# A transformer block on eight cores: projection and attention in one block of instructions, direct copies of unit 0's operands

### Which function is being tuned?

```python
x = x + attention(layernorm(x), W_q, W_k, W_v, W_o, b_o)      # 16 heads of 16, causal, S = 2048, D = 256
x = x + ffn(layernorm(x))                                     # W_exp, 10 butterfly stages, gelu, 10 stages, W_con
x = x + time_mix(layernorm(x))                                # scan with decay, Wv, Wr, Wo
x = x + ffn(layernorm(x))

def attention(x, ...):
    q, k, v = heads(x @ W_q), heads(x @ W_k), heads(x @ W_v)
    scores = where(causal, -inf, q @ k.T) / sqrt(16)
    return merge(softmax(scores) @ v) @ W_o + b_o
```

### What was edited?

- Projection and attention stand in one block of instructions, with no barrier between them; the engines wait for each other's data. The 20 idle products behind the projection become 12.
- The operands of unit 0 are copied from the SBUF tile of the parts straight to the operand tiles; the columns of W_q and W_k are put in another order, so that unit 0 has partitions 0 to 31. The DRAM tensors take only the other 96 partitions. The tile of parts is not written anew before both its stores and its copies are done.
- In the projection the next block is turned between the second and the third product of a block, and no longer ahead of them; VectorE's and ScalarE's orders follow. Inputs are loaded later, the masks are made earlier.
- The products of GpSimd that compose the paths of the matrices, and its wait for the parts, move into the lead. Some steps of the lead move.
- The product that writes a mask of 128 rows becomes four of 32 rows each, in column tiles; each begins at its own first column.

```diff
--- before.py
+++ after.py
@@ -25,7 +25,7 @@
 NBLK = BATCH * BPS
 POSTS = NBLK // 2
 EPS = 1e-5
-GAP_FILL = 20
+GAP_FILL = 12
 LEAD_WARM = (0,), (0, 1)
 WARM_UNTIL = 10
 
@@ -284,39 +284,76 @@
         pool.tensor_tensor(out, out, k.high_product[which][:, a:b + 1:b - a], ALU.add).then_inc(k.high_done[which], 1)
 
 
+def low_paths(k, pool, which):
+
+    for m in range(1, LOW):
+        here = k.paths[:, which, :, path_columns(m)].rearrange("p t (r j) -> p t r j", r=2)
+        earlier = k.paths[:, which, :, path_columns(m - 1)]
+        if m == 1:
+            pool.wait_ge(k.paths_loaded[which], 16)
+        else:
+            pool.wait_ge(k.path_step, which * (LOW - 1) + m - 1)
+        pool.tensor_tensor(here, here, earlier.unsqueeze(2).broadcast_to([P, HT, 2, 2 ** m]), ALU.mult)\
+            .then_inc(k.path_step, 1)
+
+
 UP_STAGES = list(range(LOW, STAGES))
 DOWN_STAGES = UP_STAGES[::-1]
 
 
-def project_phase(nc, k, w):
+def weight_columns(k, half, c):
+
+    pairs = []
+    for at in (0, D):
+        pairs.append((k.w_half[half][:, c, at:at + D].rearrange("q (p u x) -> q u p x", p=2, x=2 * HD),
+                      k.w_raw[:, c, at:at + D].rearrange("q (u p x) -> q u p x", p=2, x=2 * HD)))
+    return pairs + [(k.w_half[half][:, c, 2 * D:], k.w_raw[:, c, 2 * D:])]
+
+
+def direct_copy(k, eng, j, i):
+
+    dst, which, p = ((k.q_op, 0, Q_PART), (k.k_op, CT, K_PART))[i % 2]
+    i, par = i // 4, i // 2 % 2
+    eng.dma_start(dst[0][par * HALF + i:par * HALF + PROD:len(p), :, j * BLK:(j + 1) * BLK].bitcast(F32),
+                  k.part[par * HD:(par + 1) * HD, j % 2, p[i], which:which + CT].bitcast(F32))\
+        .then_inc(k.first_loaded[j], 16)
+
+
+def store_parts(k, eng, b, j):
+
+    z = j % 2
+    for m in range(2 * CT):
+        dst = k.q_parts if m < CT else k.k_parts
+        eng.dma_start(dst[b * CT + m % CT, :, 2 * HD:, j * BLK:(j + 1) * BLK].rearrange("i r s -> r i s"),
+                      k.part[2 * HD:, z, :, m, :].bitcast(F32)).then_inc(k.parts_stored[z], 16)
+
+
+def project_phase(nc, k, w, block, all_sems):
...
-        part = sb("a_parts", [P, 2, 2, 2 * CT, BLK], F32R)
+        part = k.part = sb("a_parts", [P, 2, 2, 2 * CT, BLK], F32R)
...
-        block = ctx.enter_context(nc.Block())
...
+            def late_inputs(j):
+
+                if 1 <= j < 3:
+                    sp.dma_start(k.paths[:, j - 1], w.path_weights[:, j - 1]).then_inc(k.paths_loaded[j - 1], 16)
+                if j == 1:
+                    for dst, i in ((k.row_bias[:, 0], 0), (k.row_bias[:, 1], 1), (k.bias_rest, 2)):
+                        sp.dma_start(dst, w.rows[0, i].unsqueeze(0).broadcast_to([P, D])).then_inc(rows_loaded, 16)
 
             def store(b, j):
                 t = b * BPS + j
-                z = j % 2
                 sp.wait_ge(part1, 4 * t + 4)
                 apart(sp)
                 sp.wait_ge(part2, 4 * t + 4)
                 apart(sp)
-                for m in range(2 * CT):
-                    dst = k.q_parts if m < CT else k.k_parts
-                    sp.dma_start(dst[b * CT + m % CT, :, :, j * BLK:(j + 1) * BLK].rearrange("i r s -> r i s"),
-                                 part[:, z, :, m, :].bitcast(F32)).then_inc(stored[z], 16)
+                store_parts(k, sp, b, j)
+                for i in range(ST.PIECES):
+                    direct_copy(k, sp, j, i)
 
             def load(b, j):
...
             def body(b, j):
                 if not (b == BATCH - 1 and j >= BPS - 2):
                     load(b, j + 2) if j + 2 < BPS else load(b + 1, j + 2 - BPS)
-                if (b, j) == (0, 0):
-                    late_inputs()
+                late_inputs(j)
                 if (b, j) != (0, 0):
                     if j:
                         store(b, j - 1)
                     else:
                         store(b - 1, BPS - 1)
-                if j >= 2:
-                    first_unit(k, sp, j - 2)
             sequences(sp, body)
-            store(BATCH - 1, BPS - 1)
 
         @block.gpsimd
         def _(pool):
...
             pool.memset(k.minus_half[:], -0.5).then_inc(made, 1)
+            masks()
...
-                if (b, j) == (0, 1):
-                    masks()
-                if j < 2:
-                    low_paths(j)
-                if j == 2:
+                if j == 3:
                     pool.wait_ge(rows_loaded, 3 * 16)
                     pool.tensor_tensor(k.row_bias[:, 1], k.row_bias[:, 1], k.bias_rest, ALU.add).then_inc(rows_added, 1)
                     pool.wait_ge(rows_added, 1)
             sequences(pool, body)
-            pool.wait_ge(path_step, 2 * (LOW - 1))
...
         def _(dve):
@@ -438,6 +454,7 @@
                     if m == 0 and t >= 2:
 
                         dve.wait_ge(stored[z], 16 * 2 * CT * (b * (BPS // 2) + j // 2))
+                        dve.wait_ge(k.first_loaded[j - 2], 16 * ST.PIECES)
                     dve.tensor_tensor(part[:, z, 1, m], p_qk[:, m], part[:, z, 0, m], ALU.subtract)\
                         .then_inc(part2, 1)
 
@@ -452,14 +469,15 @@
             k.norm_of_input(dve, 0, 0)
             for c in range(CT):
                 dve.wait_ge(k.w_high, c + 1)
-                dve.tensor_tensor(k.w_half[1][:, c], k.w_raw[:, c], k.w_half[0][:, c], ALU.subtract).then_inc(k.w_low, 1)
+                for (out, raw), (high, _) in zip(weight_columns(k, 1, c), weight_columns(k, 0, c)):
+                    ins = dve.tensor_tensor(out, raw, high, ALU.subtract)
+                ins.then_inc(k.w_low, 1)
             low_half_of_turned(0, 0)
             k.statistics_of_input(dve, 0, 1)
             k.norm_of_input(dve, 0, 1)
 
             def body(b, j):
-                if (b, j) == (0, 0):
-                    second_part(b, j, 0, 2 * CT)
+                second_part(b, j, 0, CT)
                 if not is_last(b, j):
                     low_half_of_turned(b, j + 1) if j + 1 < BPS else low_half_of_turned(b + 1, 0)
                 ahead = (b, j + 2) if j + 2 < BPS else (b + 1, j + 2 - BPS)
@@ -467,12 +485,9 @@
                     ahead = None
                 if ahead:
                     k.statistics_of_input(dve, *ahead)
-                if (b, j) != (0, 0):
-                    second_part(b, j, 0, CT)
+                second_part(b, j, CT, 2 * CT)
                 if ahead:
                     k.norm_of_input(dve, *ahead)
-                if (b, j) != (0, 0):
-                    second_part(b, j, CT, 2 * CT)
                 if j < HIGH:
                     wait(dve, k.high_done[1], PAIRS * j)
                     second_products(k, dve, k.down_x, j, DOWN_STAGES[j])
...
-                act.activation(k.w_half[0][:, c], k.w_raw[:, c], ACT.Copy).then_inc(k.w_high, 1)
+                for out, raw in weight_columns(k, 0, c):
+                    ins = act.activation(out, raw, ACT.Copy)
+                ins.then_inc(k.w_high, 1)
...
             def body(b, j):
                 t = b * BPS + j
                 z = j % 2
-                if t and not is_last(b, j):
-                    turn(b, j + 1) if j + 1 < BPS else turn(b + 1, 0)
                 for m in range(2 * CT):
+                    if m == CT and not is_last(b, j):
+                        turn(b, j + 1) if j + 1 < BPS else turn(b + 1, 0)
                     act.wait_ge(qk_done, 4 * t + m + 1)
                     if m == 0 and t >= 2:
                         act.wait_ge(stored[z], 16 * 2 * CT * (b * (BPS // 2) + j // 2))
+                        act.wait_ge(k.first_loaded[j - 2], 16 * ST.PIECES)
                     act.activation(part[:, z, 0, m], p_qk[:, m], ACT.Copy).then_inc(part1, 1)
-                if not t:
-                    turn(b, j + 1)
                 act.wait_ge(v_done, t + 1)
...
             def body(b, j):
                 t = b * BPS + j
                 z = j % 2
-                if t and not is_last(b, j):
-                    turn(b, j + 1) if j + 1 < BPS else turn(b + 1, 0)
                 pe.wait_ge(xt_low, CT * (t + 1))
                 for m in range(2 * CT):
+                    if m == CT and not is_last(b, j):
+                        turn(b, j + 1) if j + 1 < BPS else turn(b + 1, 0)
                     if t:
                         pe.wait_ge(part2, 4 * (t - 1) + m + 1)
                     for c in range(CT):
@@ -554,8 +570,6 @@
                             ins = pe.matmul(p_qk[:, m], w_half[l][:, c, m * P:(m + 1) * P], xt[r][:, z, c],
                                             start=(c == 0 and l + r == 0), stop=(c == CT - 1 and l == 1))
                     ins.then_inc(qk_done, 1)
-                if not t:
-                    turn(b, j + 1)
                 wait(pe, v_copied, HG * t)
...
             pe.wait_ge(ones_made, 7)
             for i in range(GAP_FILL):
+                if i == GAP_FILL - 2:
+                    pe.wait_ge(part2, 4 * NBLK)
                 warm(k, pe, p_turn[:, 0])
-            pe.wait_ge(part2, 4 * NBLK)
             pe.wait_ge(v_copied, HG * NBLK)
...
```

(117 more changed lines are left out.)

### Where does the old version spend its time?

One profiled execution on the slowest core, in us unless ns is written; L12 is line 12 of the kernel. 1 busy time (PEld: TensorE's weight loads), 2 busy tenths in 40 slices (PEclk: granted clock), 3 DMA queues, 4 the chain that ended last, 5 costly groups with the idle time before them and its releaser, 6 DMA issues. The chain is left out here.

```text
span 720.4 us, 13085 instructions; the slowest of 8 cores (712.1 to 720.4 us)
## 1 busy us (share of the span) xinstructions
PE 647.3 (90%) x4964; PEld 380.6 (53%) x4964; DVE 542.9 (75%) x735; ACT 433.9 (60%) x815; POOL 170.2 (24%) x328
## 2 busy tenths in 40 slices
PE   1789798899999999999999999879899799897987
PEld 1677343434434444344444444233588788686957
DVE  4795499988999989999998999291076787766632
ACT  2554148377788877888878888849536151633141
POOL 1450134211202222013121031270632322202020
PEclk9889799999999999999999999979899999998989
DMA  6959811192000840007400000660110000000000
GB/s 192 292 183 202 205 42 59 21 200 48 3 17 3 135 91 4 17 2 123 102 4 19 1 18 32 172 186 25 55 56 24 1 0 1 1 1 0 1 30 29
DMA packets 26214, 46.76 MB, mean 65 GB/s; under 512 B 7272, under 2 KB 13544, under 8 KB 24488
## 3 DMA queue, kind: packets, MB, share of 16 engines
q1 hardware_dynamic: 25288, 42.99, 24.6%
q10 hardware_dynamic: 864, 2.95, 1.3%
HBM read 29.54 MB, written 15.86 MB: 63 GB/s over the span
## 5 line engine op out<-in xcount | busy, mean ns | idle before, releaser
L989 ACT ACTIVATE prob<-p_score 128x512 f32<-128x512 f32 x510 | 277.1, 611 | 74.0 <-PE p_score L1013 65.5
L854 DVE TENSOR_REDUCE part_max<-p_peak 128x2 f32<-128x1024 f32 x224 | 267.5, 1216 | 27.3 <-PE p_peak L1047 25.0
L1047 PE MATMUL p_peak<-k_op,q_op 48*128 48x512 f32 (+3 forms) x640 | 195.6, 424 | 0.0
L1013 PE MATMUL p_score<-q_op,k_op 50*128 50x512 f32 (+3 forms) x601 | 189.4, 408 | 3.6 <-DVE part_max L854 1.5
L1075 PE MATMUL p_out<-prob,v_op 128*32 128x256 f32 (+3 forms) x2008 | 166.7, 410 | 0.9 <-ACT o_t L995 0.4
L1013 PEld LDWEIGHTS p_score<-q_op,k_op 50*128 50x128 f32 x601 | 87.6, 186 | 97.0 <-DVE part_max L854 49.9
L796 POOL TENSOR_SCALAR_AFFINE_SELECT prob<-prob 128x256 f32<-128x256 f32 (+1 forms) x112 | 52.0, 481 | 193.0 <-ACT prob L989 193.0
L1047 PEld LDWEIGHTS p_peak<-k_op,q_op 48*128 48x128 f32 x640 | 88.0, 187 | 14.2 <-issue 13.8
L1075 PEld LDWEIGHTS p_out<-prob,v_op 128*32 128x32 f32 x2008 | 41.3, 108 | 75.2 <-issue 39.3
L1758 PE MATMUL d_h<-x_t,up_half 128*128 128x512 f32 x288 | 74.4, 418 | 4.8 <-PEq L612 2.7
L1771 PE MATMUL d_y<-down_half,d_hidden 128*128 128x256 f32 x576 | 75.3, 292 | 3.6 <-DVE d_hidden L1497 3.6
(11 more groups left out here) (169 smaller groups left out, 677.1 us busy)
## 6 DMA issues: line engine op xcount, KB each, us to landing
q_op<-q_parts SPq DMA_DIRECT2D x18, 256.0 KB, 8.6
k_op<-k_parts SPq DMA_DIRECT2D x18, 256.0 KB, 8.6
q_parts<-a_parts SPq DMA_DIRECT2D x8, 512.0 KB, 6.4
k_parts<-a_parts SPq DMA_DIRECT2D x8, 512.0 KB, 10.0
ctx<-o_t SPq DMA_DIRECT2D x16, 256.0 KB, 2.0
x_early<-in_x SPq DMA_DIRECT2D x4, 512.0 KB, 7.8
num<-ctx SPq DMA_DIRECT2D x16, 128.0 KB
inv_rows<-inv SPq DMA_DIRECT2D x16, 128.0 KB
```

What stands on the lines that cost most here:

```text
L854: dve.tensor_reduce(part_max[:, g, 2 * p:2 * p + 2, at], tile, AX.X, ALU.max)\
L989: act.activation(prob[:, i % ST.PBUF, par, :], bank_of(u, z, s, par), ACT.Exp, scale=SCALE)\
L1013: return pe.matmul(out[:, at:at + n], k_op[z][half(par, ROWS), p, kb * P:(kb + 1) * P], q_op[z][half(par, ROWS), p, q0:q0 + n], start=True ...
L1047: return pe.matmul(bank[:, at:at + n], q_op[y][half(par, PROD), p, q0:q0 + P], k_op[y][half(par, PROD), p, key:key + n], start=start, stop ...
```

### What were the times without the change?

| what | us |
|---|---|
| median of 3 runs | 731.1 |
| the profiled execution | 723.2 |
| its span (first to last instruction, slowest core) | 720.4 |
| TensorE busy | 647.3 (90%) |
| VectorE busy | 542.9 (75%) |
| ScalarE busy | 433.9 (60%) |
| GpSimd busy | 170.2 (24%) |

### Did it help?

New time over old: 0.9534, so faster.

The kernel after takes 706.5 us (median of 4 runs, 696.66 to 720.87) against 731.1 us. The medians differ by 24.6 us. The ratio on record is 0.9534, interval 0.9438 to 0.963, that is about 34 us less. Measured again in another session, beside 11 runs of the kernel before, the ratio was 0.9673, interval 0.9589 to 0.9757, that is 24 us less. In many launches at least one core runs a long stretch behind the projection with its TensorE at half clock (1.2 of 2.4 GHz), which costs that core 14 to 19 us (medians of such executions against the others, before and after), and the slowest core is the time.

A forecast was written before the change was run, and what follows sets the result against it. Up to the lead's end no engine was taken to limit throughout: TensorE and VectorE hand over work, then the barrier, then VectorE's reductions. Savings of 8 + 1 + 3 = 12 us took 731 to 719 us, 711 to 727 in 8 of 10 cases.

The forecast's parts named there:

- The barrier: Between projection and attention: without it the lead starts near 69 us, not 76.8 us; 8 us gone, the largest term.
- The clock behind the gap: At the start of the lead: TensorE comes to it without an idle stretch behind it; 1 us given for that.
- The projection: TensorE's 4.66 and 2.27 us waits for normalised input can be hidden by two products ahead of each turn; 3 us counted.
- The masks: In some 80 mask steps: four column-tiled pieces overlap and cost about what one product did; 0, within 4 us either way.
- The strongest way to a slower kernel: Mask pieces do not overlap, eight cost 0.8 us a step; 80 steps add 40 us, 759 us; slower by over 1%: 0.07.
- The start of the sum: The whole kernel's time before the change, 731 us, from which the predicted 12 us were taken to reach 719 us.

### Why the time fell by more than was predicted

The main cause is that TensorE waits less, or works less at half clock, in four places; the stages of a core are 23.5 us shorter in sum. In order of size: the barrier between projection and attention had held all engines until SyncE had issued its copies and stores (8.0 us); a mask's weights were not loaded under the products with V that run ahead of it (6.6 us); GpSimd's products of the paths had slowed VectorE in the projection (3.8 of 5.2 us); and TensorE ran at half clock behind the idle time at the barrier (2.8 us). The prediction had added up 12 us. What it lacked is above all the mask, which it put at nothing, and beside it about 2 us each in the projection and in the clock.

**The barrier, predicted 8 us: right in size.** The prediction let the lead start 8 us earlier without the barrier, as its first group needs only operands copied long before. From the last product with W_v to the first mask product it was 11.2 us and is 3.2. With the barrier put back alone it was 11.3 us again and the median core 10 us slower; with 16 of SyncE's issues moved ahead of it, 22.2 us. The barrier itself is cheap: in the kernel before TensorE goes on 0.41 to 0.45 us behind SyncE's last issue (76.36 and 76.81 us on one core), with the barrier put back 0.5 to 0.7 us. What was expensive is that all engines waited for a queue in which each copy takes 0.6 us and a store 0.5 to 1.6 us, and whose last copies the first steps of the lead did not need. The prediction had the size and the place and had not named SyncE.

**The clock behind the gap, predicted 1 us: mis-sized, 2.8 us.** The kernel before ran 6 to 9 us of the lead at the lower clock level on seven of eight cores, the kernel after none on seven of eight. In the kernel before with 24 more idle products in the wait, and the gap as long as ever, the four cores without half clock had leads of 58.1 to 58.7 us, where the kernel before has 61.2 us and the kernel after 58.4. So the clock is worth about 3 us here. The other parts of the change in the lead nearly cancel: with whole masks put back in the kernel after it took 57.1 us, so the pieces cost 1 us there, and the moved steps, which were not tried alone, give about as much.

**The projection, predicted 3 us from the new order: wrong in its cause, 5.2 us in size.** The prediction read two waits of TensorE for normalised input, 4.66 and 2.27 us, and took them for a matter of order. The new order does hide the first, and it brings others: in the kernel after TensorE waits 1.0 us for normalised input and 2.8 to 4.4 us for the turned block, on one core behind a wait of 6.64 us of ScalarE for the direct copies. The prediction had named that price (the parts' tile waits for 12 copies) and not seen that it takes all. With the old order put back in the kernel after, the first wait was 3.95 us, the others were gone, and the projection stayed at 48.5 us. With GpSimd's products of the paths moved in the kernel before, and nothing else, it went from 53.4 to 49.6 us. Eight of VectorE's products took 6.46 us beside GpSimd's and 3.24 us without, and TensorE's second wait, 2.0 to 2.6 us on the eight cores, stood behind them: it fell to 0.4 us or nothing. The first stood ahead of them and lost only 0.7 us. So the step that failed is that the prediction did not ask what made VectorE late. The Trainium skill, "SBUF — State Buffer", section "Who interferes with whom", says that a VectorE instruction with two inputs in SBUF contends with a GpSimd instruction that reads SBUF; the trace agrees, those eight products read two SBUF tiles each. The remaining 1.4 us were not isolated; later loads, fewer copies through DRAM and less time at half clock (0 to 3.4 us up to the end of the projection in the kernel after, 3.4 to 6.8 us with the paths moved) are candidates. Six of GpSimd's products still run in the projection of the kernel after, and there too VectorE's eight beside them take twice as long or more (core 1):

```profile
42.36 6.13 POOL L296 TENSOR_TENSOR paths<-paths 128x32 f32<-128x32 f32 x6 [0.27 <-POOL row_bias L443]
43.15 7.21 DVE L273 SCALAR_TENSOR_TENSOR up_x<-down_x,high_w,up_matrix 128x256 f32<-128x256 f32 x8
```

**The masks, predicted 0 within 4 us: wrong, 6.6 us.** The prediction compared the time of the pieces with that of the whole mask and found them equal, which they are (0.32 and 0.31 us up to the next product). It did not ask when the mask can start. A mask's weights for the whole array began to load 0.57 us behind the start of the products with V in 32-column tiles (which take 0.64 us); pieces in the same tile shape load their weights under those products and start at 0.46 us. That is 0.12 us in each of 61 mask steps behind the first score. The attention has the same 10.2 us at half clock in both kernels. With column masks alone it went from 368.5 to between 361.5 and 362.4 us on the three cores that had no more half clock in it than before, with whole masks put back it went from 361.9 to 368.4 us. The Trainium skill, "TensorE: Matmul & The Clock Gate", section "The mechanism", says in its list of what overlaps that weight loads overlap with products in flight only when their row groups differ (above it, it also has them go ahead into the background weight buffer). The trace differs from the list: the pieces' loads and the products with V both span all 128 rows, and they overlap from 149.63 to 149.96 us; the measurement decides. Why the whole mask's load does not go ahead is argued from these rows, not shown.

**The strongest way to a slower kernel**, pieces that run one after the other for 40 us, did not come: eight pieces take what two masks took.

**The start of the sum, 731 us, is a mixed number.** In 24 of 31 launches of the kernel before at least one core had a mean granted clock under 0.96; the launches without one took 717.8 to 723.6 us, as the traced execution with its 723.2 us. From launches without such a core to launches without such a core it is 720.9 to 698.6 us (medians), 22 us, near the sum of the stages. The other 12 us of the first ratio are which launches had such a core. That 731.1 less 23.5 us comes to 707.6, near the measured 706.5 us, is in part luck, as it depends on that mixture in both kernels. Such executions are rarer in the kernel after (6 of 80 executions of a core against 61 of 248), and the cause of that stays open: with column masks alone they were 27 of 32, with the wait at the barrier filled 12 of 40.

### What carries over to other kernels?

Ahead of a barrier between two stages, look at the engine with the longest queue, the DMA issuer too, and not only at those that compute: here sixteen issues of a queue cost every engine 11 us. When an instruction's shape changes, compare when it can start behind its neighbour, not only how long it takes: here a mask in the tile shape of the products ahead started 0.12 us sooner, with its own time unchanged. Follow a wait one step further, to what made the awaited engine late: here two engines that both read SBUF slowed each other (6.46 against 3.24 us) without any wait between them. And when an order hides one wait, add up all of them: here 3.95 us were hidden and as much came back elsewhere.

### What was not expected of the hardware?

- A core can run 54.6 us of a launch at half clock with its engines busy before and behind it. The windows view of the kernel after, core 3:

```profile
60.00:90.00 30.00, 29.36 (x202) 13.04 (x201) 26.49 (x28) 11.18 (x27) 11.76 (x17) 1.00 0.55 123
90.00:150.00 60.00, 56.55 (x201) 21.15 (x200) 36.53 (x38) 23.83 (x52) 19.46 (x32) 0.54 0.17 55
```

  Its TensorE had been 98% busy in the 30 us before (29.36 of 30.00). Its lead took 76.3 us where the others took 57.7 to 58.5.
- 7 us saved in the attention by column masks alone did not show in the time of the launch (733.3 against 731.0 us), because 27 of 32 executions of a core had a mean granted clock under 0.96.
- TensorE's eight weight loads for pieces of 32 columns (0.33 us in all) stood under running products; two loads for 128 columns did not, and the mask started 0.12 us later.
